# Value weights in quarters, split key joins and reordered attention scaling in an attention and mixture-of-experts layer on eight cores

## The chip, the cores and the metric

The program runs on the 8 cores of one Trainium2 chip, four to a die. Core b gets batch b of the input; the cores share nothing but the chip. The metric is the device time in microseconds (us) of the slowest core. All times of instructions below are those of core 7, the slowest in the profiled execution, counted from the start of its span.

## The reference

Per batch (2048 tokens x 1024 features):

```python
xn = _layernorm(x, axis=-1)
# attention, 16 heads of 64
qkv = xn @ w_qkv.T + b_qkv;  q = silu(q);  k = softmax(k, axis=tokens)
kv = einsum('bhnd,bhne->bhde', k, v);  out = einsum('bhnd,bhde->bhne', q, kv)
out = layernorm(out, ln_g, ln_b) * sigmoid(gate_mlp(xn))
attn = out @ w_out.T + b_out
# experts: top 2 of 8, capacity 769 a batch
w = softmax(top2(xn @ Wr.T));  ffn = sum_k w_k * (xn @ We[expert_k])
return x + attn + ffn
```

## The kernel before

Five engines run programs of their own, in the order in which they are written; semaphores join them. Tokens go in 16 tiles of 128 (x tile t). The work goes in stages, and TensorE has the same order of stages.

**The V stage** (L853 to L874). For each x tile SyncE requests 512 KB (`load_x`, L234), VectorE takes its statistics (L528 to L531), ScalarE the root (L390), VectorE its reciprocal and the shift (L509, L514), ScalarE writes the normalised tile in bf16 to `qb` (L395), TensorE transposes it (8 matmuls against the identity, L859), and VectorE copies the result into `xT` (L519). VectorE's program is one loop over t: statistics of tile t, root of tile t, then the copy of tile t-1. A V unit (L872) is 8 matmuls of 512 columns; `V_UNITS` lists the units and `TURN_BEFORE[x]` says ahead of which unit x tile x is transposed. The first eight tiles run first against the left half of the value weights, then against the right half. ScalarE evicts each unit (L401), and normalises tile t three units ahead of the unit that its transposes precede. The value weights come from GpSimd's queue, where a transfer also turns f32 into bf16: the left half in two pieces (L282), the right half once x tile 5 has landed (L303), the key weights once x tile 15 has (L305, L307). SyncE requests x tiles 0 and 1, waits until the first piece of the weights has landed (L247), and then requests tiles 2 to 7; after tile 5 is normalised (L250) it stores each normalised tile and requests tile 8+t behind it.

**The key stage** (L880 to L935), 32 units u, four to each of 8 feature blocks f. In step u TensorE runs k(u) (8 matmuls of 512 columns, L888, once exp(u-3) is done), turns exp(u-2) (L897), and multiplies exp(u-3) with V (L907). VectorE takes the maximum of k(u) (L776), ScalarE the exponential (L425) and an eviction (L414). The blocks' four parts are joined on VectorE by `join_a` (u = 2 mod 4) and `join_b` (u = 3 mod 4): `join_b` waits for a small exponential of ScalarE (L430), makes the factors in four small instructions (L744 to L750) and adds up four products (L754 to L764), between maxima u and u+1. From u = 13 VectorE also works off the routing of the experts: `next(routing, None)` runs one segment of the generator `route`, in every step but u = 3 mod 4. Segment 7 (L589 to L596) ends with `h_v`; TensorE waits for it in step 23 (L928) and then counts positions (L928 to L933), whose result segment 9 waits for. Segments left over run in the next stage and end with one-hot tables (L706 to L717), for which TensorE waits (`tab_v`, L1049; matmuls L1052).

**The attention stage** (L1017 to L1047), steps s = 0 to 20, i = s-4. TensorE's step: a unit of q (L968), attention of tile i (L998, waits for `n_a`, that is, until tile i-1 has left its two banks), a gate half (L957), a second unit of q, transposes of the scaled tile i-1 (L1011, `turn_z`, waits for `n_v`), a gate half. VectorE's step: statistics of attention tile i (L803 to L809), the product with the gate of tile i-1 (L817), then scaling and shift of tile i (L823, L826, which signals `n_v`) once ScalarE has normalised it (L472). GpSimd makes the inverse root in three small instructions (L331 to L335). From s = 15 gathered rows are turned for the experts (L949, copy L813), from s = 16 expert units (L984) take the place of the q units; q ends with step 15.

**The rest** is expert matmuls (L1073) and the output projection (L1098), untouched by the change.

```python
for t in range(NT + 1):        # VectorE, V stage
    if t == 8: x_turned(7)
    if t < NT: ...             # statistics and root of tile t
    if 1 <= t and t != 8: x_turned(t - 1)
```

## Time and profile before

| | |
|---|---|
| median of 3 runs | 557.46 us (556.47 to 558.16) |
| profiled execution, own time | 558.33 us |
| its span on core 7 | 556.6 us |
| spans of the other cores | 551.0 to 555.0 us |
| TensorE matmuls busy | 476.9 us, 86% of the span |
| VectorE, ScalarE, GpSimd busy | 251.0, 202.4, 161.3 us |
| share of the chain that ended last | TensorE 49%, VectorE 14%, issue 14%, DMA 12%, ScalarE 6% |

The span is the time from the first to the last instruction of a core; the rest of the 558.33 us lies around it. "Busy" is the time in which an engine executes; matmuls are pipelined, so their busy time runs over a little into the next one's, and the pace of matmuls is read from the starts. The chain follows the last instruction back, at each step to what released it.

### The profile page before, as it was taken

What the parts mean: (1) busy time and instruction counts of PE and PEld (TensorE: products, weight loads), DVE (VectorE), ACT (ScalarE), POOL (GpSimd) and SP (SyncE); (2) the same over time, 40 slices, a digit from 0 to 9 for tenths busy, and PEclk for the clock granted to TensorE, in tenths of its full rate; (3) what the DMA queues carried; (4) which work ended last, traced back from release to release, by engine and by line L of the source; (5) the groups of instructions that cost most, each with busy time, mean ns of one, the idle gap of its engine ahead of it and who ended that gap; (6) DMA issues with size and microseconds to landing.
All of it is one profiled execution on the core that took longest, in us unless ns stands there. A gap on an engine that the chain in (4) does not pass through costs nothing.

```text
span 556.6 us, 9650 instructions; the slowest of 8 cores (551.0 to 556.6 us)
## 1 busy us (share of the span) xinstructions
PE 476.9 (86%) x2916; PEld 234.7 (42%) x2916; DVE 251.0 (45%) x498; ACT 202.4 (36%) x350; POOL 161.3 (29%) x228
## 2 busy tenths in 40 slices
PE   1489999999897888989888789999999979986994
PEld 1244554445453354445445444444444434432331
DVE  4464631246767665656557611111111101084687
ACT  3265654444454425556545522222222222100000
POOL 3000300007001303334545431142222644363461
PEclk9899999999988889999989999999999998998998
DMA  9799999646996953878897953299435796579997
GB/s 154 228 168 323 244 229 198 183 131 83 154 165 95 142 86 47 111 105 116 114 151 116 203 142 112 95 197 200 132 118 165 203 166 130 165 220 306 339 275 245
DMA packets 43615, 94.00 MB, mean 169 GB/s; under 512 B 6832, under 2 KB 10928, under 8 KB 43568
## 3 DMA queue, kind: packets, MB, share of 16 engines
q0 software_dynamic: 22992, 45.37, 49.9%
q1 hardware_dynamic: 17008, 43.79, 24.0%
q10 hardware_dynamic: 3568, 4.24, 2.3%
q8 instruction: 28, 0.46, 0.4%
q14 instruction: 19, 0.16, 0.1%
HBM read 96.78 MB, written 22.81 MB: 215 GB/s over the span
## 4 chain that ended last, share of the span: by engine, by line
PE 49%; DVE 14%; issue 14%; DMA 12%; ACT 6%; POOL 3%; DVEq 1%; ACTq 0%; SPq 0%; POOLq 0%
PE ps L1073 16%; PE ps L888 9%; PE ps L872 9%; DMA big<-eo_d,sl_i 5%; PE ps L968 3%; ACT qb L454 3%; DMA big<-x_tm 3%; PE ps L984 2%; DMA qb<-xs_d,tok_i 2%; DMA big<-wv_t 2%; ACT nb L472 2%; PE ps L916 1%; DVE xT L817 1%; DVE st L803 1%; PE ps L907 1%
## 5 line engine op out<-in xcount | busy, mean ns | idle before, releaser
L1073 PE MATMUL ps<-wk,xgt 128*128 x496 | 113.3, 382 | 7.2 <-ACT qb L454 5.5
L454 ACT ACTIVATE qb<-ps,wsl 128x512 bf16<-128x512 f32 x78 | 53.6, 688 | 115.5 <-PE ps L1073 99.4
L829 DVE COPY xgt<-pb 128x1024 bf16<-128x1024 bf16 x33 | 22.8, 691 | 129.7 <-PE pb L949 125.8
L1073 PEld LDWEIGHTS ps<-wk,xgt 128*128 128x128 bf16 x496 | 48.5, 98 | 62.5 <-issue 13.8
L1098 PE MATMUL ps<-big,xT 128*128 128x512 bf16 x256 | 60.4, 388 | 4.9 <-DVE big L848 4.9
L872 PE MATMUL ps<-big,xT 128*128 128x512 bf16 x256 | 61.0, 394 | 2.4 <-DMA big<-wv_t 2.3
L888 PE MATMUL ps<-xT,big 128*128 128x512 bf16 x256 | 62.8, 391 | 0.0
L968 PE MATMUL ps<-xT,big 128*128 128x512 bf16 x256 | 60.7, 384 | 0.0
L351 POOL DMA_INDIRECT qb<-xs_d,tok_i x31 | 30.2, 974 | 70.3 <-PE pb L949 68.4
L230 POOL DMA_DIRECT2D wk<-we x64 | 35.4, 591 | 43.9 <-PE ps L888 40.8
L1098 PEld LDWEIGHTS ps<-big,xT 128*128 128x128 bf16 x256 | 23.9, 99 | 36.9 <-issue 12.2
L872 PEld LDWEIGHTS ps<-big,xT 128*128 128x128 bf16 x256 | 25.1, 101 | 31.3 <-issue 6.0
L472 ACT ACTIVATE nb<-ps,rs 128x512 bf16<-128x512 f32 x32 | 23.1, 773 | 41.5 <-POOL rs L335 41.5
L888 PEld LDWEIGHTS ps<-xT,big 128*128 128x128 bf16 x256 | 24.0, 100 | 31.2 <-issue 9.1
L968 PEld LDWEIGHTS ps<-xT,big 128*128 128x128 bf16 x256 | 24.2, 99 | 25.4 <-issue 1.8
L984 PE MATMUL ps<-wk,xgt 128*128 128x512 bf16 x128 | 31.1, 391 | 2.3 <-ACT qb L443 2.3
L949 PE MATMUL pb<-ident_b,qb 128*128 128x128 bf16 x312 | 23.8, 219 | 10.5 <-DMA qb<-xs_d,tok_i 3.2
L776 DVE TENSOR_REDUCE nmx<-ps 128x1 f32<-128x512 f32 x32 | 21.9, 690 | 23.3 <-PE ps L888 21.6
L425 ACT ACTIVATE big<-ps,nmx 128x512 bf16<-128x512 f32 x32 | 22.0, 687 | 27.3 <-DVE nmx L776 27.2
L949 PEld LDWEIGHTS pb<-ident_b,qb 128*128 128x128 bf16 x312 | 18.2, 97 | 26.0 <-issue 25.9
L859 PE MATMUL pb<-ident_b,qb 128*128 128x128 bf16 x128 | 11.4, 241 | 19.3 <-ACT qb L395 19.3
L375 POOL DMA_INDIRECT big<-eo_d,sl_i x16 | 15.3, 958 | 40.2 <-DVE big L839 18.4
(184 smaller groups left out, 581.2 us busy)
## 6 DMA issues: line engine op xcount, KB each, us to landing
big<-x_tm SPq DMA_DIRECT2D x32, 512.0 KB, 10.2
wk<-we POOLq DMA_DIRECT2D x64, 256.0 KB, 10.3
eo_d<-qb SPq DMA_DIRECT2D x39, 256.0 KB
big<-x_fm SPq DMA_DIRECT2D x8, 1024.0 KB, 10.2
xs_d<-qb SPq DMA_DIRECT2D x16, 256.0 KB, 11.5
y<-big SPq DMA_DIRECT2D x16, 256.0 KB
y<-big ACTq DMA_DIRECT2D x16, 256.0 KB
big<-wk_t POOLq DMA_DIRECT2D x2, 1024.0 KB, 29.2
```

The lines of the kernel that those rows point to most:

```text
L230: g.dma_start(out=wk8[k][:, 1024 * e:1024 * (e + 1)], in_=we[e][128 * k:128 * (k + 1), :]).then_inc(ld_w[e], 16)
L351: g.indirect_dma_start(out=qb[:, n % 4, :], out_offset=None, in_=xs_d, in_offset=bass.IndirectOffsetOnAxis(ap=tok_i[:, ORDER[n]:ORDER[n] + ...
L454: a.activation(qb[:, 4 + n % 4, 512 * h:512 * (h + 1)], bank(expert_bank(2 * n + h)), AF.Copy, scale=wsl[:, ORDER[n]:ORDER[n] + 1]).then_i ...
L472: m = a.activation(nb[:, i % 2, 512 * h:512 * (h + 1)], bank(4 + h), AF.Identity, bias=rs2[:, i % 2, 3:4], scale=rs2[:, i % 2, 1:2])
L829: v.tensor_copy(xgt[:, m % 2, :], bank_t(6 + m % 2)).then_inc(tg_v, 1)
L872: i = t.matmul(bank(n % 4), xT[:, k, 128 * x:128 * (x + 1)], wstrip(2, h)[:, k, :], start=(k == 0), stop=(k == KC - 1))
L888: i = t.matmul(bank(u % 3), big[:, k, 3072 + 128 * f:3072 + 128 * (f + 1)], xT[:, k, 512 * c:512 * (c + 1)], start=(k == 0), stop=(k == KC ...
L949: i = t.transpose(bank_t(6 if n <= 4 else 6 + n % 2)[:, 128 * k:128 * (k + 1)], qb[:, n % 4, 128 * k:128 * (k + 1)], ident_b[:])
L968: m = t.matmul(bank(n % 3), big[:, k, 7168 + 128 * f:7168 + 128 * (f + 1)], xT[:, k, 512 * c:512 * (c + 1)], start=(k == 0), stop=(k == KC ...
L984: m = t.matmul(bank(expert_bank(2 * n + h)), xgt[:, n % 2, 128 * k:128 * (k + 1)], wk8[k][:, 1024 * b + 512 * h:1024 * b + 512 * (h + 1)], ...
L1073: m = t.matmul(bank(expert_bank(2 * n + h)), xgt[:, n % 2, 128 * k:128 * (k + 1)], wk8[k][:, bass.ds(at, 512)], start=(k == 0), stop=(k == ...
L1098: m = t.matmul(bank((m2 + 4) % 8), xT[:, k, 128 * x:128 * (x + 1)], big[:, k, 512 * h:512 * (h + 1)], start=(k == 0 and x < 8), stop=(k == ...
```

## The change

- The value weights come in three transfers on GpSimd's queue: columns 0 to 255 at the start, columns 256 to 511 once x tile 4 has landed, columns 512 to 1023 once x tile 7 has. The V units of the first eight x tiles are cut to match: 8 units of 256 columns, 8 more, then 8 of 512. There are 40 units in place of 32 (`VU`), and `TURN_BEFORE` is moved to suit.
- SyncE requests x tiles 0 to 7 one behind the other, without the wait for the weights, and waits for 8 normalised tiles, not 6, before the stores and the next requests.
- `join_b` is cut in two: its four small instructions stay at u = 3 mod 4, the four products (`join_c`) move to u = 0 mod 4, behind that step's maximum. Routing segments run in every step but u = 0 mod 4. TensorE's logits transposes move from step 15 to 14, the position counts from step 23 to 22, ScalarE's exponential for the routing weights from 23 to 21.
- In the attention stage VectorE scales and shifts tile i-1 behind the statistics of tile i, ahead of the gate product of tile i-1. TensorE transposes tile i-1 behind the second gate half, not ahead of it.

```diff
@@ -28,8 +28,10 @@
 ORDER = STATIC + list(range(E, NTILE))
 W_QUARTERS = [(e, j) for e in (3, 2, 4, 5, 6) for j in range(4)]
 
-V_UNITS = [(t, 0) for t in range(8)] + [(t, 1) for t in range(8)] + [(t, h) for t in range(8, NT) for h in range(2)]
-TURN_BEFORE = [0, 0, 1, 2, 3, 4, 5, 6, 12, 14] + [16 + 2 * (t - 10) for t in range(10, NT)]
+V_UNITS = ([(t, 0, 256) for t in range(8)] + [(t, 256, 256) for t in range(8)] + [(t, 512, 512) for t in range(8)]
+           + [(t, lo, 512) for t in range(8, NT) for lo in (0, 512)])
+VU = len(V_UNITS)
+TURN_BEFORE = [0, 0, 1, 2, 3, 4, 5, 6, 20, 22] + [24 + 2 * (t - 10) for t in range(10, NT)]
 ROUTER_AT = {u: k for k, u in enumerate((3, 4, 5, 6, 7, 9, 10, 12))}
 
 
@@ -242,12 +244,9 @@
                 s.dma_start(out=fm(k), in_=x_fm[128 * k:128 * (k + 1), :].rearrange("p (s n) -> p s n", s=2)
                             ).then_inc(ld_fm[k % 4], 16)
 
-            load_x(0)
-            load_x(1)
-            s.wait_ge(ld_wv[0], 16)
-            for t in range(2, 8):
+            for t in range(8):
                 load_x(t)
-            s.wait_ge(xn_a, 6)
+            s.wait_ge(xn_a, 8)
             for t in range(8):
                 store_x(t)
                 load_x(8 + t)
@@ -278,9 +277,10 @@
         def gpsimd_program(g):
             g.iota(jp[:], [[1, 128]], base=0, channel_multiplier=-1,
                    allow_small_or_imprecise_dtypes=True).then_inc(cst_jp, 1)
-            for j in range(2):
-                g.dma_start(out=wstrip(2, 0)[:, 4 * j:4 * j + 4, :],
...
-                            in_=cc(wv_t)[:, 4 * j:4 * j + 4, 0:512]).then_inc(ld_wv[j], 16)
+            def load_wv(q, lo, hi):
+                g.dma_start(out=big[:, :, 2048 + lo:2048 + hi], in_=cc(wv_t)[:, :, lo:hi]).then_inc(ld_wv[q], 16)
+
+            load_wv(0, 0, 256)
             g.memset(eps_sb[:], EPS)
             g.memset(ones_b[:], 1.0)
             g.memset(wr_z[:], 0.0)
...
@@ -299,8 +299,10 @@
             g.wait_ge(cst_g, 1)
             g.dma_start(out=eo_d[ZROW:ZROW + 1, :], in_=kv_sb[0:1, :, :].rearrange("p c e -> p (c e)")
                         ).then_inc(st_z, 16)
-            g.wait_ge(ld_x[5], 16)
-            g.dma_start(out=wstrip(2, 1), in_=cc(wv_t)[:, :, 512:1024]).then_inc(ld_wv[2], 16)
+            g.wait_ge(ld_x[4], 16)
+            load_wv(1, 256, 512)
+            g.wait_ge(ld_x[7], 16)
+            load_wv(2, 512, 1024)
             g.wait_ge(ld_x[7], 32)
             g.dma_start(out=big[:, :, 3072:3584], in_=cc(wk_t)[:, :, 0:512]).then_inc(ld_wk[0], 16)
             g.dma_start(out=bv_rep[:], in_=bv.broadcast_to([128, D])).then_inc(ld_bvr, 16)
@@ -396,11 +398,11 @@
                              scale=rs[:, t:t + 1]).then_inc(xn_a, 1)
 
             def v_evict(n):
-                t, h = V_UNITS[n]
+                t, lo, width = V_UNITS[n]
                 a.wait_ge(v_pe, n + 1)
-                a.activation(vtile(t)[:, 512 * h:512 * (h + 1)], bank(n % 4), AF.Copy).then_inc(v_a, 1)
-
-            for n in range(-3, KU):
+                a.activation(vtile(t)[:, lo:lo + width], bank(n % 4, 0, width), AF.Copy).then_inc(v_a, 1)
+
+            for n in range(-3, VU):
                 for t in range(NT):
                     if TURN_BEFORE[t] - 3 == n or (n == -3 and TURN_BEFORE[t] == 0):
                         normalise(t)
@@ -421,14 +423,14 @@
                     if u >= 4:
                         a.wait_ge(te_pe, u - 3)
                     if u == 0:
-                        a.wait_ge(v_pe, KU)
+                        a.wait_ge(v_pe, VU)
                     a.activation(expk(u), bank(u % 3), AF.Exp, bias=nmx[:, u:u + 1],
                                  accum_out=sme[:, u:u + 1]).then_inc(ex_a, 1)
                 if u >= 7 and u % 4 == 3:
                     f = (u - 7) // 4
                     a.wait_ge(cm_v, f + 1)
                     a.activation(cb[:, 8:12], cb[:, 0:4], AF.Exp, bias=cb[:, 4:5]).then_inc(sc_a, 1)
-                if u == 23:
+                if u == 21:
                     a.wait_ge(w0_v, 1)
                     a.activation(rf[:, 13, 32:48], rf[:, 13, 16:32], AF.Exp).then_inc(w0_a, 1)
 
@@ -748,18 +750,20 @@
                 v.reciprocal(cb[:, 17:18], cb[:, 16:17]).then_inc(dd, 1)
                 v.wait_ge(dd, n + 3)
                 v.tensor_scalar(cb[:, 20:24], cb[:, 8:12], cb[:, 17:18], None, op0=ALU.mult).then_inc(dd, 1)
+
+            def join_c(f, n):
+                kb = bank(4 + f % 2)
                 v.wait_ge(kv_pe, 4 * f + 4)
-                v.wait_ge(dd, n + 4)
-                kb = bank(4 + f % 2)
+                v.wait_ge(dd, n)
                 v.scalar_tensor_tensor(acc[:, 0, :], kb[:, 0:128], cb[:, 20:21], bv_rep[:, 128 * f:128 * (f + 1)],
                                        op0=ALU.mult, op1=ALU.add).then_inc(dd, 1)
-                v.wait_ge(dd, n + 5)
+                v.wait_ge(dd, n + 1)
                 v.scalar_tensor_tensor(acc[:, 1, :], kb[:, 128:256], cb[:, 21:22], acc[:, 0, :],
                                        op0=ALU.mult, op1=ALU.add).then_inc(dd, 1)
-                v.wait_ge(dd, n + 6)
+                v.wait_ge(dd, n + 2)
                 v.scalar_tensor_tensor(acc[:, 0, :], kb[:, 256:384], cb[:, 22:23], acc[:, 1, :],
                                        op0=ALU.mult, op1=ALU.add).then_inc(dd, 1)
-                v.wait_ge(dd, n + 7)
+                v.wait_ge(dd, n + 3)
                 for s in (slice(0, 64), slice(64, 128)):
                     i = v.scalar_tensor_tensor(kv_sb[s, f, s], kb[s, 384 + s.start:384 + s.stop],
                                                cb[s, 23:24], acc[s, 0, s], op0=ALU.mult, op1=ALU.add)
...
@@ -770,7 +774,7 @@
             n += 1
             v.wait_ge(dd, n)
             v.tensor_tensor(ws[:], ws16[:, 0:E], ws16[:, E:2 * E], ALU.add).then_inc(ws_v, 1)
-            for u in range(KU + 4):
+            for u in range(KU + 5):
                 if u < KU:
                     v.wait_ge(k_pe, u + 1)
                     v.tensor_reduce(nmx[:, u:u + 1], bank(u % 3), AX.X, ALU.max, negate=True).then_inc(mx_v, 1)
@@ -779,11 +783,14 @@
                     v.wait_ge(st_z, 16)
                 if u >= 7 and u % 4 == 3:
                     join_b((u - 7) // 4, n)
-                    n += 7
+                    n += 4
+                if u >= 8 and u % 4 == 0:
+                    join_c((u - 8) // 4, n)
+                    n += 3
                 if u >= 6 and u % 4 == 2:
                     join_a((u - 6) // 4, n)
                     n += 1
-                if 13 <= u < KU and u % 4 != 3:
+                if 13 <= u < KU and u % 4 != 0:
                     next(routing, None)
 
             for s in range(NSTEP + 1):
...
@@ -811,6 +818,12 @@
                     turned = s - 15
                     v.wait_ge(tg_pe, turned + 1)
                     v.tensor_copy(xgt[:, turned % 2, :], bank_t(6 if turned <= 4 else 7)).then_inc(tg_v, 1)
+                if 1 <= i:
+                    v.wait_ge(n_a, i)
+                    v.tensor_tensor(nb[:, (i - 1) % 2, :], nb[:, (i - 1) % 2, :], g_rep[:], ALU.mult).then_inc(dd, 1)
+                    n += 1
+                    v.wait_ge(dd, n)
+                    v.tensor_tensor(nb[:, (i - 1) % 2, :], nb[:, (i - 1) % 2, :], b_rep[:], ALU.add).then_inc(n_v, 1)
                 if i >= 1:
                     v.wait_ge(tz_pe, i)
                     v.wait_ge(ga_a, 2 * i)
@@ -818,12 +831,6 @@
                         xT[:, :, 128 * (i - 1):128 * i], gt[:, (i - 1) % 2, :].rearrange("p (c n) -> p c n", c=KC),
                         1.0, bank_t(6).rearrange("p (c n) -> p c n", c=KC),
                         op0=ALU.add, op1=ALU.mult).then_inc(z_v, 1)
-                if 0 <= i < NT:
-                    v.wait_ge(n_a, i + 1)
-                    v.tensor_tensor(nb[:, i % 2, :], nb[:, i % 2, :], g_rep[:], ALU.mult).then_inc(dd, 1)
-                    n += 1
-                    v.wait_ge(dd, n)
-                    v.tensor_tensor(nb[:, i % 2, :], nb[:, i % 2, :], b_rep[:], ALU.add).then_inc(n_v, 1)
             for m in range(6, NTILE):
                 v.wait_ge(tg_pe, m + 1)
                 v.tensor_copy(xgt[:, m % 2, :], bank_t(6 + m % 2)).then_inc(tg_v, 1)
...
@@ -859,21 +866,17 @@
                         i = t.transpose(bank_t(6 + x % 2)[:, 128 * k:128 * (k + 1)],
                                         qb[:, x % 8, 128 * k:128 * (k + 1)], ident_b[:])
                     i.then_inc(tx_pe, 1)
-                x, h = V_UNITS[n]
+                x, lo, width = V_UNITS[n]
                 t.wait_ge(tx_v, x + 1)
-                if h == 0:
-                    t.wait_ge(ld_wv[0], 16)
-                    t.wait_ge(ld_wv[1], 16)
-                else:
-                    t.wait_ge(ld_wv[2], 16)
+                t.wait_ge(ld_wv[lo // 256], 16)
                 if n >= 4:
                     t.wait_ge(v_a, n - 3)
                 for k in range(KC):
-                    i = t.matmul(bank(n % 4), xT[:, k, 128 * x:128 * (x + 1)], wstrip(2, h)[:, k, :],
-                                 start=(k == 0), stop=(k == KC - 1))
+                    i = t.matmul(bank(n % 4, 0, width), xT[:, k, 128 * x:128 * (x + 1)],
+                                 big[:, k, 2048 + lo:2048 + lo + width], start=(k == 0), stop=(k == KC - 1))
                 i.then_inc(v_pe, 1)
             t.wait_ge(wr_v, 1)
-            t.wait_ge(v_a, KU)
+            t.wait_ge(v_a, VU)
             for k in range(KC):
                 i = t.matmul(bank(3)[:, 0:16], ones_b[:], wr_b[:, k, 0:16], start=(k == 0), stop=(k == KC - 1))
             i.then_inc(ws_pe, 1)
@@ -918,12 +921,12 @@
                                      start=(k == 0), stop=(k == KC - 1), tile_position=(0, 32 * c),
                                      skip_group_check=True)
                     i.then_inc(rt_pe, 1)
-                if u == 15:
+                if u == 14:
                     t.wait_ge(lg_v, 1)
                     for j in range(4):
                         i = t.transpose(bank(3)[:, 128 * j:128 * (j + 1)], rf[:, j, :], ident_f[:])
                     i.then_inc(lg_pe, 1)
-                if u == 23:
+                if u == 22:
                     t.wait_ge(h_v, 1)
                     t.matmul(bank(3)[:, 0:128], ltri_b[:], hbf[:], start=True, stop=False, skip_group_check=True)
                     for d in range(1, NT):
...
@@ -1041,10 +1044,10 @@
                         m.then_inc(g1_pe, 1)
                 else:
                     expert_half_static(s - 16, 1)
+                if 0 <= i < NT:
+                    gate_half(i, 1)
                 if i >= 1:
                     turn_z(i - 1)
-                if 0 <= i < NT:
-                    gate_half(i, 1)
                 if s == 3:
                     t.wait_ge(tab_v, 2)
                     for k2 in range(2):
```

TensorE's first instructions, around the transposes of x tile 7 (L859 before, L866 now; the V units are L872 and L875). Before:

```order
L859 MATMUL pb<-ident_b,qb 128x128 x8
L872 MATMUL ps<-big,xT 128x512 x8
L859 MATMUL pb<-ident_b,qb 128x128 x8
L872 MATMUL ps<-big,xT 128x512 x48
L859 MATMUL pb<-ident_b,qb 128x128 x8
```

Now:

```order
L866 MATMUL pb<-ident_b,qb 128x128 x8
L875 MATMUL ps<-big,xT 128x256 x8
L866 MATMUL pb<-ident_b,qb 128x128 x8
L875 MATMUL ps<-big,xT 128x256 x80
L875 MATMUL ps<-big,xT 128x512 x32
```

Between the transposes of two x tiles stands a unit of 256 columns where one of 512 stood, and behind those of tile 7 there are 10 units of 256 columns and 4 of 512 before tile 8's turn comes, where 6 of 512 stood.

VectorE in the key stage, from maximum 20 to maximum 22 (maximum: L776 before, L780 now; the products of the join: L754 to L764, now L758 to L768). Before:

```order
L776 TENSOR_REDUCE nmx<-ps 128x1 [waits k_pe]
L581 SCALAR_TENSOR_TENSOR rf<-rf 128x128
L583 TENSOR_REDUCE rf<-rf 128x16 [waits rr]
L585 TENSOR_TENSOR rf<-rf 128x128 [waits rr]
L586 TENSOR_TENSOR rf<-rf 128x16
L776 TENSOR_REDUCE nmx<-ps 128x1 [waits rr,k_pe]
L589 SCALAR_TENSOR_TENSOR rf<-rf,iota_e 128x128
L592 TENSOR_REDUCE rf<-rf 128x16 [waits rr]
L594 TENSOR_TENSOR rf<-rf 128x128 [waits rr]
L596 TENSOR_TENSOR hbf<-rf 128x128 [waits rr]
L776 TENSOR_REDUCE nmx<-ps 128x1 [waits k_pe]
```

Now:

```order
L780 TENSOR_REDUCE nmx<-ps 128x1 [waits rr,k_pe]
L758 SCALAR_TENSOR_TENSOR acc<-ps,cb,bv_rep 128x128 [waits kv_pe,dd]
L761 SCALAR_TENSOR_TENSOR acc<-ps,cb,acc 128x128 [waits dd]
L764 SCALAR_TENSOR_TENSOR acc<-ps,cb,acc 128x128 [waits dd]
L768 SCALAR_TENSOR_TENSOR kv_sb<-ps,cb,acc 64x64 [waits dd]
L768 SCALAR_TENSOR_TENSOR kv_sb<-ps,cb,acc 64x64
L780 TENSOR_REDUCE nmx<-ps 128x1 [waits k_pe]
L591 SCALAR_TENSOR_TENSOR rf<-rf,iota_e 128x128
L594 TENSOR_REDUCE rf<-rf 128x16 [waits rr]
L596 TENSOR_TENSOR rf<-rf 128x128 [waits rr]
L598 TENSOR_TENSOR hbf<-rf 128x128 [waits rr]
L780 TENSOR_REDUCE nmx<-ps 128x1 [waits k_pe]
```

The products stood ahead of maximum 20 and stand behind it now, where segment 6 stood; segment 6 stands ahead of it. Segment 7, which ends with the instruction for which TensorE waits (L596, now L598), stays behind maximum 21.

VectorE in the attention stage, one step (statistics L803 to L809, now L810 to L816; gate product L817, now L830; scaling and shift L823 and L826 in both). Before:

```order
L803 BN_STATS st2<-ps 128x6 [waits at_pe]
L804 BN_STATS st2<-ps 128x6
L809 BN_AGGR mv2<-st2 128x2 [waits dd,n_a]
L817 SCALAR_TENSOR_TENSOR xT<-gt,pb 128x8x128 [waits tz_pe,ga_a]
L823 TENSOR_TENSOR nb<-nb,g_rep 128x1024 [waits n_a]
L826 TENSOR_TENSOR nb<-nb,b_rep 128x1024 [waits dd]
```

Now:

```order
L810 BN_STATS st2<-ps 128x6 [waits at_pe]
L811 BN_STATS st2<-ps 128x6
L816 BN_AGGR mv2<-st2 128x2 [waits dd,n_a]
L823 TENSOR_TENSOR nb<-nb,g_rep 128x1024 [waits n_a]
L826 TENSOR_TENSOR nb<-nb,b_rep 128x1024 [waits dd]
L830 SCALAR_TENSOR_TENSOR xT<-gt,pb 128x8x128 [waits tz_pe,ga_a]
```

Scaling and shift stand ahead of the gate product and belong to the tile before the one whose statistics precede them.

## Rows read from the trace of the kernel before

**Rows 1.** The chain that ended last, V stage: start us, us, what.

```profile
1.62 9.50 DMA big<-wv_t
...
41.72 10.36 PE ps L872 x48
52.08 0.45 PE pb L859 x8
```

**Rows 2.** Timeline, V stage: start us, us, engine, line, op, tiles, [idle before <-releaser].

```profile
8.78 0.68 DVE L528 BATCH_NORM_STATS2 st<-big 128x6 f32<-128x512 f32 x1
...
16.25 3.47 PE L872 MATMUL ps<-big,xT 128*128 128x512 bf16 x8 [2.34 <-DMA big<-wv_t]
...
23.59 0.68 DVE L528 BATCH_NORM_STATS2 st<-big 128x6 f32<-128x512 f32 x1
...
24.66 1.01 PE L859 MATMUL pb<-ident_b,qb 128*128 128x128 bf16 x8 [4.95 <-ACT qb L395]
...
26.73 0.68 DVE L528 BATCH_NORM_STATS2 st<-big 128x6 f32<-128x512 f32 x1
...
36.90 0.68 DVE L528 BATCH_NORM_STATS2 st<-big 128x6 f32<-128x512 f32 x1
...
41.12 0.61 PE L859 MATMUL pb<-ident_b,qb 128*128 128x128 bf16 x8 [0.64 <-ACT qb L395]
...
61.24 0.87 POOL L305 DMA_DIRECT2D big<-wk_t  x1 [34.73 <-DMA big<-x_tm]
...
91.03 0.35 PE L878 MATMUL ps<-wr_b,ones_b 128*128 128x16 bf16 x8 [0.84 <-ACT big L401]
```

**Rows 3.** Busy time by stretch; the last three: granted clock, DMA share, GB/s.

```profile
12.00:14.00 2.00, 1.01 (x8) 0.78 (x8) 0.16 (x1) 0.75 (x1) 0.00 (x0) 1.00 1.11 135
...
20.00:22.00 2.00, 0.00 (x0) 0.00 (x0) 1.47 (x3) 0.00 (x0) 0.00 (x0) 1.00 1.02 322
22.00:24.00 2.00, 0.00 (x0) 0.00 (x0) 1.33 (x5) 1.13 (x2) 0.00 (x0) 0.72 0.87 291
```

**Rows 4.** The page, DMA issues: out<-in, engine, count, KB each, us to landing.

```profile
big<-wk_t POOLq DMA_DIRECT2D x2, 1024.0 KB, 29.2
```

**Rows 5.** Timeline, key stage, steps 20 to 24.

```profile
152.10 0.38 PE L897 MATMUL pb<-ident_b,big 128*128 128x128 bf16 x4 [2.19 <-ACT big L425]
...
152.78 3.49 PE L888 MATMUL ps<-xT,big 128*128 128x512 bf16 x8
...
153.99 0.29 DVE L596 TENSOR_TENSOR hbf<-rf 128x128 bf16<-128x128 f32 x1
...
156.38 0.69 DVE L776 TENSOR_REDUCE nmx<-ps 128x1 f32<-128x512 f32 x1 [1.10 <-PE ps L888]
...
156.56 0.22 PE L928 MATMUL ps<-hbf,ltri_b 128*128 128x128 bf16 x1
...
157.52 1.89 PE L888 MATMUL ps<-xT,big 128*128 128x512 bf16 x8
```

**Rows 6.** Timeline, TensorE at the end of the routing.

```profile
203.70 3.96 PE L1052 MATMUL ps<-big,qb 128*128 128x156 bf16 x32 [2.18 <-DVE big L717]
```

**Rows 7.** Timeline, attention stage, one step and TensorE in step 16.

```profile
219.46 1.45 ACT L472 ACTIVATE nb<-ps,rs 128x512 bf16<-128x512 f32 x2 [2.65 <-POOL rs L335]
...
221.01 0.69 DVE L823 TENSOR_TENSOR nb<-nb,g_rep 128x1024 bf16<-128x1024 bf16 x1 [1.78 <-ACT nb L472]
221.05 0.61 PE L998 MATMUL ps<-kv_sb,qb 128*128 128x128 bf16 x8 [1.26 <-ACT nb L472]
...
222.42 0.69 DVE L803 BATCH_NORM_STATS2 st<-ps 128x6 f32<-128x512 f32 x1
...
223.88 0.21 DVE L809 BATCH_NORM_AGGREGATE mv<-st 128x2 f32<-128x12 f32 x1 [0.17 <-DVE st L804]
...
225.79 1.45 ACT L472 ACTIVATE nb<-ps,rs 128x512 bf16<-128x512 f32 x2 [2.75 <-POOL rs L335]
...
285.30 3.19 PE L984 MATMUL ps<-wk,xgt 128*128 128x512 bf16 x8 [2.33 <-ACT qb L443]
```

2 lines of the change are left out of this document (1 added, 1 removed).

## The prediction

> **What bounds the kernel now.** I read the page first: TensorE is the busiest engine, but three stages hold waits of its own, and the change touches just these. So I read its timeline stage by stage.
>
> In the V stage a unit of 512 columns takes 1.73 us (10.36 for six) and the transposes of a tile 0.45 us [rows 1]. TensorE works without a gap from 41.12, the transposes of x tile 7, to the end of the stage at 90.2, 0.84 before the next row [rows 2]. Its start is set by others. The first piece of the weights lands 9.50 us after its request [rows 1], the second is in at 16.25, where the first unit starts [rows 2]. Tiles 2 to 7 are requested only at about 11.1; tile 2 is transposed at 24.66. From there a chain over VectorE and ScalarE sets the pace, one tile in 3.14 us (26.73 less 23.59); tile 7's statistics start at 36.90 and its transposes 4.2 us later [rows 2]. While that chain runs, TensorE has one unit to do for each tile.
>
> In the key stage VectorE is the late engine from step 16 on. TensorE waits 2.19 us for an exponential, and the k unit behind that wait takes 3.3 us (152.78 to the next row but one, less the transposes), which is the 1.2 GHz level where 1.73 is the 2.4 GHz one [rows 1, 5]. VectorE's load then runs on unbroken to the one-hot tables, for which TensorE waits 2.18 us [rows 6]. What VectorE loses between steps 20 and 36 therefore reaches the end.
>
> In the attention stage the step is 6.33 us (219.46 to 225.79), a ring over statistics, GpSimd, ScalarE and, between them, VectorE's scaling and shift: TensorE does attention at 221.05, while VectorE is at scaling (221.01) and can start the statistics only at 222.42 [rows 7].
>
> **The V stage.** Removed: SyncE's wait and 9.5 us of delay for tiles 2 to 7. Added: eight more units, eight more evictions. A unit of 256 columns should take half of 1.73, 0.87 us, as 128-column matmuls (0.45/8 = 0.056 us) and 512-column ones (0.216) keep nearly the ratio 1 to 4 [rows 1]. ScalarE's evictions are hidden behind them.
>
> The first unit now needs the quarter. It is requested at 1.62 as before, but with all eight tiles in the queues. The tiles write 4.19 MB at 291 to 322 GB/s, 13.0 to 14.4 us; the quarter writes 0.52 MB at the 135 GB/s at which the weights alone moved, 3.9 us, or 7.7 if its rows of half the length take as long each [rows 3]. The data flow from about 2.3. The DMA engines are busy throughout, so the last of the two lands between 19.2 (2.3 + 13.0 + 3.9) and 24.4 (2.3 + 14.4 + 7.7). The quarter has 1024 rows as the two halves had, more than the tiles have, and starts later: in even turns it is the last. I take **22.4**, nearer the late end. The Trainium skill (DMA: Bandwidth & Descriptors, section Specifications) has 512 bytes as the least transfer that runs at line rate, and the quarter's rows write just 512: by it the 3.9 would hold, a landing at about 19.9 and +1.5 for the stage; no row here shows pieces of that size. Meanwhile VectorE does tiles 0 to 3 and stops: its copy of tile 2 waits for transposes that stand behind the first unit.
>
> From there: the unit at the 1.2 GHz level, half of 3.47, is 1.74 us; from tile 2's transposes to tile 4's statistics 2.07 (24.66 to 26.73); three tiles at 3.14; 4.2 to the transposes of tile 7 [rows 2]. Sum 17.4, so these start at 39.8, 1.3 us earlier than 41.12. But TensorE has more left then. Six units were done before; now six half ones. Left are 10 units of 0.87, 24 of 1.73, nine transposes of 0.45 and about 0.15: 54.4 us, against 49.1 before. The stage ends at 94.2, **4.0 us later** (ends 0.8 and 6.0). In short, 5.2 us of matmuls lose their cover. The quarter would have to land by 18.4 to break even.
>
> Tiles 8 to 15 are requested 4 to 5 us later (eight normalised tiles, not six). This costs nothing: tile 8 is transposed some 16 us after tile 7. The key weights, requested when tile 15 is in (61.24), took 29.2 us in the median [rows 2, 4]; the first of them has slack, but some 5 us of it goes. The later two transfers of the value weights have over 10 us.
>
> **The key stage.** Moving the products behind the maximum gives maximum 20 some 0.7 us sooner and takes it back by maximum 21: VectorE has the same instructions between maxima 19 and 21. `h_v` therefore comes when it came, at 154.3 (153.99 + 0.29). TensorE waited for it after k(23); now it waits before k(23). Counts take 0.96 (157.52 less 156.56), so k(23) starts at 155.4 and not at 152.78, and ends at 157.1 at the 2.4 GHz level, 158.7 at 1.2 GHz. Maximum 23, at 156.38 before, moves by 1.0 or by 2.5 us [rows 5]. TensorE would idle about 1.5 us, do 0.45 of work and idle 2.2 more; after 2.19 it was at the low level, so I take **+2.5** (ends 0 and 3.5). One routing segment more runs in the loop, and one less behind it: zero, as VectorE does not pause in between. The logits' transposes (step 14, 0.4 us) and the exponential at 21 are early enough.
>
> **The attention stage.** Count from the start a of attention. Statistics start at a + 0.71, the aggregate 1.46 later, scaling 0.15 later, both together 1.5, and TensorE can transpose at a + 3.9. Before, those stood ahead and waited for nothing. Now the transposes (0.45) and the next q unit (1.73) come behind: next attention at a + 6.1, against 6.33 [rows 1, 7]. The ring over GpSimd and ScalarE alone would be 0.71 + 1.46 + 1.91 (223.88 to 225.79) + 1.45 + 0.14 = 5.7, but TensorE's order does not let it through. In three steps TensorE makes the gate's hidden layer too (L1039, 8 matmuls of 512 columns, 1.73), which fills the wait: 0.45 + 0.22 + 1.73 + 1.73 + 0.22 + 0.45 + 1.73 = 6.5, some 6.6. Tiles 0 to 10: 7 x (-0.23) + 3 x 0.3 = -0.7. In step 15 TensorE waited 2.33 for the last q eviction and then ran 3.19 for 1.73 [rows 7]; now that wait is about 1.2 and the clock stays full, -1.1 and -1.5, less 0.6 for the copy of the gathered rows, which stands ahead of the scaling: -2.0. The next three steps have that copy too: 3 x 0.4 = +1.2. The last transposes of the stage come 0.4 later. Sum **-1.1** (ends -2.5 and +1).
>
> **Sum:** 4.0 + 2.5 - 1.1 = +5.4 us. The later stages only shift. The profiled execution took 558.33, 0.9 over the median, so it would be 563.7; against the median of 557.46, **562.9**.
>
> **Rivals.** *B, the quarter passes the tiles.* If the engines let the weights' queue go ahead, the quarter lands about 11.1, as the first piece did [rows 1]. Then VectorE's chain never stops; it was at tile 1 at 8.78, reaches tile 7 at 8.78 + 6 x 3.14 = 27.6, transposes at 31.8, and the stage ends at 86.2, -4.0. With +2.5 and -1.1, -2.6 in all: 554.9. The point of decision, with the other terms, is a landing before 17.0. For it: the pieces moved at full rate when alone. Against: nothing in the trace shows one queue ahead of the other. The Trainium skill (DMA: Bandwidth & Descriptors, section Queues, rings and completion order) says that an engine takes turns between queues a packet of several descriptors at a time; by that rule larger packets on the weights' queue would give B.
>
> *C, the low clock stays.* Between tiles 3 and 7 TensorE idles 1.8 us in each 3.14 (less 0.87 and 0.45). If TensorE is at 1.2 GHz when tile 7 comes, that costs what it cost in step 23, 3.3 less 1.73, or 1.6; once more behind a second stall of the key stage, 1.6: +3.2, 566.1. For it, an idle stretch of 2.19 was followed by the low level; against, 1.26 in each attention step was not [rows 5, 7].
>
> *D, nearly nothing.* The quarter at 19.2 (+0.8), full clock after the counts (+1.0), attention -1.8: 557.5. For it, the quarter writes half as much as the two pieces did; against, every one of the three ends has to be met.
>
> **Chances.** A measurement of this kernel can tell about 0.3%, 1.7 us. Forecast 0.50 (559.3 to 565.5), B 0.20, C 0.13, D 0.17. B is the faster side, D the same, the rest slower: 0.20, 0.17, 0.63. Range: from 554.0, B with 0.9 off the key stage, to 567.0, C with the quarter 0.9 later.
>
> **What would show it.** First V unit at about 22, quarter last to land; tile 7's transposes near 40, with the stage's end near 94. A wait of TensorE for VectorE ahead of the counts in step 22, and maximum 23 later by 2 more than maximum 22. TensorE waiting for `n_v` ahead of L1014, with attention steps of 6.1 and 6.6, and a shorter wait in step 16. I am wrong if the first unit starts before 17, or if TensorE starts the counts without a wait.

## The result, and the profile after

The changed kernel took **569.53 us** (median of four runs, 568.95 to 570.8) against 557.81 for the kernel before (556.47 to 558.22): ratio 1.0217, 95% interval 1.0192 to 1.0243, about 12 us slower. The forecast was 562.9 with a range to 567.0. The direction was right and the size was not.

The profiled execution's slowest core is now core 3. Where a core is not named, numbers below are medians over the eight cores of one profiled execution, since the cores differ by 1.6 us (after) to 4.4 us (before) in when TensorE transposes tile 2. By stage:

| | before | after |
|---|---|---|
| first V unit | 16.5 | 24.3 |
| transposes of tile 7 | 40.4 | 41.4 |
| from there to the V stage's end | 49.1 | 54.8 |
| V stage ends | 89.5 | 96.2 |
| matmuls for the one-hot table start | 202.9 | 211.5 |
| attention of tile 0 | 208.4 | 215.4 |
| attention of tile 15 | 306.3 | 317.8 |

So the V stage gives 6.7 us, key stage and routing 1.9 up to the table, of which 1.6 are won back at once, and the attention stage, forecast as a gain of 1.1, costs 4.5.

The chain of waits of the kernel after, V stage (start us, us, what), has the quarter where [rows 1] have a piece that took 9.50:

```profile
1.62 22.80 DMA big<-wv_t
```

Its timeline, V stage (start us, us, engine, line, operation, tiles, and the idle time before with what ended it), answers to [rows 2]:

```profile
24.38 0.88 POOL L281 DMA_DIRECT2D big<-wv_t  x1 [5.80 <-DMA big<-x_tm]
...
24.55 1.86 PE L875 MATMUL ps<-big,xT 128*128 128x256 bf16 x8 [7.25 <-DMA big<-wv_t]
27.38 0.69 DVE L521 COPY xT<-pb 128x1024 bf16<-128x1024 bf16 x1 [6.13 <-PE pb L866]
...
29.41 1.04 PE L875 MATMUL ps<-big,xT 128*128 128x256 bf16 x8
...
41.65 0.61 PE L866 MATMUL pb<-ident_b,qb 128*128 128x128 bf16 x8 [1.67 <-ACT qb L397]
...
97.28 0.35 PE L881 MATMUL ps<-wr_b,ones_b 128*128 128x16 bf16 x8 [0.84 <-ACT big L403]
```

GpSimd's row at 24.38 is the request that waits for tile 7: tile 7 (in at 23.84) and the quarter (24.42) land within 0.6 us of each other. The two queues did share in about even turns: between 8 and 18 us the weights' queue moved 620 packets and the tiles' queue 661. VectorE stands still for 6.13 us at the copy of tile 2. From 27.38 on the chain has its old pace, and TensorE now idles 1.7 us ahead of each tile's transposes where it idled 0.6 to 1.0. The key weights are in when the V stage ends: the only wait ahead of the next stage is the 0.84 for ScalarE's eviction.

Busy time by stretch (the last three: granted clock, DMA share, GB/s), against [rows 3]:

```profile
2.00:4.00 2.00, 0.00 (x0) 0.00 (x0) 1.99 (x4) 0.00 (x0) 2.00 (x6) 1.00 0.75 165
...
6.00:8.00 2.00, 0.00 (x0) 0.00 (x0) 0.00 (x0) 0.00 (x0) 0.26 (x1) 1.00 0.86 220
...
12.00:14.00 2.00, 0.25 (x3) 0.28 (x4) 1.61 (x4) 1.38 (x2) 0.00 (x0) 1.00 1.07 305
...
22.00:24.00 2.00, 0.00 (x0) 0.00 (x0) 0.00 (x0) 0.59 (x1) 0.00 (x0) 1.00 1.26 171
```

Only the middle of the transfer came near the 291 to 322 GB/s that I had put in for the tiles; its start ran at 165 to 220 and its end at 171. The end is a tail: a transfer is cut into parts for the 16 DMA engines, and those of the quarter were in between 20.4 and 24.4.

Timeline, key stage, maxima 22 and 23, counts and the one-hot table, against [rows 5, 6]:

```profile
160.62 0.29 DVE L598 TENSOR_TENSOR hbf<-rf 128x128 bf16<-128x128 f32 x1
160.83 0.69 DVE L780 TENSOR_REDUCE nmx<-ps 128x1 f32<-128x512 f32 x1
161.06 0.22 PE L931 MATMUL ps<-hbf,ltri_b 128*128 128x128 bf16 x1 [2.30 <-DVE hbf L598]
...
162.01 3.35 PE L891 MATMUL ps<-xT,big 128*128 128x512 bf16 x8
165.47 0.69 DVE L780 TENSOR_REDUCE nmx<-ps 128x1 f32<-128x512 f32 x1 [3.56 <-PE ps L891]
...
211.82 2.35 PE L1055 MATMUL ps<-big,qb 128*128 128x156 bf16 x32 [1.07 <-DVE big L719]
```

Maximum 23 now comes 4.64 us behind maximum 22, where it came 2.18 behind: 2.5 later, as forecast. But TensorE waits only 1.07 us for the table and its 32 matmuls take 2.35 us at the 2.4 GHz level, where [rows 6] have 2.18 and 3.96.

Timeline, attention stage, one step (attention of tile 3 to the next) and the end of step 15, against [rows 7]:

```profile
234.36 0.61 PE L1001 MATMUL ps<-kv_sb,qb 128*128 128x128 bf16 x8
235.07 0.70 DVE L810 BATCH_NORM_STATS2 st<-ps 128x6 f32<-128x512 f32 x1 [0.88 <-PE ps L1001]
...
236.54 0.21 DVE L816 BATCH_NORM_AGGREGATE mv<-st 128x2 f32<-128x12 f32 x1 [0.17 <-DVE st L811]
236.67 0.67 DVE L823 TENSOR_TENSOR nb<-nb,g_rep 128x1024 bf16<-128x1024 bf16 x1
236.92 0.50 POOL L333 TENSOR_SCALAR rs<-mv 128x1 f32<-128x1 f32 x1 [2.29 <-DVE mv L816]
...
237.44 0.69 DVE L826 TENSOR_TENSOR nb<-nb,b_rep 128x1024 bf16<-128x1024 bf16 x1
237.57 1.00 POOL L335 TENSOR_TENSOR rs<-rs,mhalf 128x1 f32<-128x1 f32 x1
...
239.15 1.45 ACT L474 ACTIVATE nb<-ps,rs 128x512 bf16<-128x512 f32 x2 [2.64 <-POOL rs L337]
...
240.49 0.69 ACT L445 ACTIVATE qb<-ps,col_sb 128x512 bf16<-128x512 f32 x1
...
241.33 0.61 PE L1001 MATMUL ps<-kv_sb,qb 128*128 128x128 bf16 x8 [0.61 <-ACT qb L445]
...
292.41 0.61 PE L1014 MATMUL pb<-ident_b,nb 128*128 128x128 bf16 x8 [1.50 <-DVE nb L826]
...
294.51 2.73 PE L987 MATMUL ps<-wk,xgt 128*128 128x512 bf16 x8 [1.49 <-ACT qb L445]
```

Statistics start 0.71 us after attention, as meant. But ScalarE starts 4.79 us after attention, where 1.37 + 1.46 + 1.91 made 4.74 in [rows 7]: what the statistics win, GpSimd loses. All of GpSimd's operations on one tile (the view of the tile `rs`; min/median/max in ns):

```profile
L333 POOL TENSOR_SCALAR rs<-mv x16: 235/496/502, 218.2 to 320.7; 128x1 f32<-128x1 f32 x16
L335 POOL TENSOR_TENSOR rs<-rs,mhalf x16: 572/998/1057, 218.6 to 321.1; 128x1 f32<-128x1 f32 x16
```

In the kernel before, the same view has medians of 235 and 571 ns. The first operation is held up in tiles 1 to 10, the second in all but tile 0. From tile 11 on a copy out of PSUM stands ahead of the scaling on VectorE, and the first operation is back at 235 to 241. In the step above the first now ends just behind the scaling (237.42 and 237.34) and the second 0.44 us behind the shift (238.57 and 238.13).

### The profile page after: what moved, and what is told of

Same layout as the page of the kernel before. It is cut to its first block, busy times and chain, and to the rows that moved or that the text cites. A ratio compares the mean times of both kernels' runs of the same rounds, so it can differ in the third digit from the quotient of the medians.

```text
span 567.3 us, 9802 instructions; the slowest of 8 cores (562.3 to 567.3 us)
## 1 busy us (share of the span) xinstructions
PE 472.9 (83%) x2980; PEld 239.3 (42%) x2980; DVE 251.4 (44%) x498; ACT 204.9 (36%) x358; POOL 172.5 (30%) x228
## 4 chain that ended last, share of the span: by engine, by line
PE 49%; DVE 16%; issue 14%; DMA 12%; ACT 5%; POOL 3%; DVEq 1%; ACTq 0%; SPq 0%; POOLq 0%
PE ps L1076 16%; PE ps L875 9%; PE ps L891 7%; DMA big<-eo_d,sl_i 5%; PE ps L971 4%; DMA big<-wv_t 4%; ACT qb L456 3%; PE ps L987 3%; DMA big<-x_tm 2%; PE ps L1001 2%; DVE st L810 1%; PE ps L919 1%; DVE st L811 1%; PE pb L1014 1%; DMA qb<-xs_d,tok_i 1%
## 5 line engine op out<-in xcount | busy, mean ns | idle before, releaser
L1076 PE MATMUL ps<-wk,xgt 128*128 x496 | 111.9, 379 | 7.1 <-ACT qb L456 5.3
L875 PE MATMUL ps<-big,xT 128*128 128x512 bf16 (+1 forms) x320 | 59.7, 343 | 7.5 <-DMA big<-wv_t 7.2
L1101 PE MATMUL ps<-big,xT 128*128 128x512 bf16 x256 | 60.2, 388 | 6.0 <-DVE big L855 6.0
L232 POOL DMA_DIRECT2D wk<-we x64 | 35.4, 590 | 46.5 <-PE ps L891 41.8
L875 PEld LDWEIGHTS ps<-big,xT 128*128 128x128 bf16 x320 | 31.2, 100 | 30.5 <-issue 8.0
L1101 PEld LDWEIGHTS ps<-big,xT 128*128 128x128 bf16 x256 | 24.0, 99 | 37.8 <-issue 12.8
L474 ACT ACTIVATE nb<-ps,rs 128x512 bf16<-128x512 f32 x32 | 23.2, 777 | 43.7 <-POOL rs L337 40.9
L971 PEld LDWEIGHTS ps<-xT,big 128*128 128x128 bf16 x256 | 24.3, 99 | 25.7 <-issue 2.4
L780 DVE TENSOR_REDUCE nmx<-ps 128x1 f32<-128x512 f32 x32 | 22.1, 691 | 26.9 <-PE ps L891 25.0
L866 PE MATMUL pb<-ident_b,qb 128*128 128x128 bf16 x128 | 11.2, 238 | 22.0 <-ACT qb L397 22.0
L377 POOL DMA_INDIRECT big<-eo_d,sl_i x16 | 16.9, 1056 | 37.6 <-DVE big L846 18.7
```

Source lines behind the costliest of these rows:

```text
L232: g.dma_start(out=wk8[k][:, 1024 * e:1024 * (e + 1)], in_=we[e][128 * k:128 * (k + 1), :]).then_inc(ld_w[e], 16)
L474: m = a.activation(nb[:, i % 2, 512 * h:512 * (h + 1)], bank(4 + h), AF.Identity, bias=rs2[:, i % 2, 3:4], scale=rs2[:, i % 2, 1:2])
L875: i = t.matmul(bank(n % 4, 0, width), xT[:, k, 128 * x:128 * (x + 1)], big[:, k, 2048 + lo:2048 + lo + width], start=(k == 0), stop=(k == ...
L971: m = t.matmul(bank(n % 3), big[:, k, 7168 + 128 * f:7168 + 128 * (f + 1)], xT[:, k, 512 * c:512 * (c + 1)], start=(k == 0), stop=(k == KC ...
L1076: m = t.matmul(bank(expert_bank(2 * n + h)), xgt[:, n % 2, 128 * k:128 * (k + 1)], wk8[k][:, bass.ds(at, 512)], start=(k == 0), stop=(k == ...
L1101: m = t.matmul(bank((m2 + 4) % 8), xT[:, k, 128 * x:128 * (x + 1)], big[:, k, 512 * h:512 * (h + 1)], start=(k == 0 and x < 8), stop=(k == ...
```

## Experiments

Sixteen runs; e13 and e14 repeat e1 and e2 on another chip. Each ratio is against runs of the kernel before on the same chip. The first four take the change apart.

**e1_v_stage, e13_v_stage_again: the V stage of the change alone.** The diff is the part of the change for `V_UNITS`, `TURN_BEFORE`, the requests and the eviction.

> Only the V stage of the change (quarters, all eight tiles requested at once), key and attention stages as before. Theory P (the cost adds up by stage; the quarter lands last, near 24, and the half-width units lose their cover): first V unit at 24, transposes of tile 7 near 41.4, stage end near 96 against 89.5 in the median of the cores before, so +6.5 us in all, of the 11.9 of the whole change, and an attention step as before (6.4). Rival Q (the later arrival of tiles 8 to 15 and of the key weights disturbs the stages behind): more than +8, with a wait for a transfer ahead of the first key unit. Rival R (most of the cost is in the attention stage and grows only because the V stage is late): +3 or less.

**e2_key_stage, e14_key_stage_again: the key joins alone**, with counts, logits' transposes and exponential one step or two earlier.

> Only the key joins in two parts, with the counts a step earlier. Theory P: TensorE waits about 2.3 us ahead of the counts and max 23 comes 2.5 us later, the wait ahead of the one-hot table's matmuls starts some 2 us later than before, but these 32 matmuls then run in 2.35 us and not in 3.96, as the idle stretch ahead of them is shorter, so attention of tile 0 is 0.3 us later: total +0.3 (0 to +1). Rival (the forecast's own step, the delay reaches the end whole): +2.0 to +2.5, with the table's matmuls still at 3.9.

**e3_attention: the attention order alone**, on VectorE and TensorE.

> Only the attention stage's order: statistics ahead of scaling and shift on VectorE, the gate's second half ahead of the transposes on TensorE. Theory P (GpSimd's small operations on the statistics now run beside VectorE's scaling and shift, which read two operands in SBUF, and are held up by them): GpSimd's two first operations take 0.50 and 1.00 us, not 0.235 and 0.57, in nearly every tile; attention of tile 15 is 4.5 us later after attention of tile 0 than before (102.4, not 97.9): total +4.5. Rival (GpSimd is slow because of something that the later V stage brings, such as transfers or descriptors that fall beside it): GpSimd at 0.235 and 0.57 here, steps of 6.1 and the total 1 us below before.

**e4_x_at_once_halves: only the requests.**

```diff
-            load_x(0)
-            load_x(1)
-            s.wait_ge(ld_wv[0], 16)
-            for t in range(2, 8):
+            for t in range(8):
                 load_x(t)
-            s.wait_ge(xn_a, 6)
+            s.wait_ge(xn_a, 8)
```

> Before, with all eight tiles requested at once, but the value weights in the two pieces of before (1024 rows of 1 KB in all, where the quarter has 1024 rows of 512 bytes) and units of 512 columns. Theory S (what the landing takes is set by the number of rows, not by their bytes): the second piece lands near 24 as the quarter did; tile 7 is turned near 43 and 49.1 us follow, stage end near 92, +2.5 us. Rival T (bytes set it): it lands near 26.5, stage end 94.5 and +5. Either way the difference to the quarters is the cover that half-width units lose: 5.3 us for one landing.

Measured, with the two combinations that came later (in us: tile 7, what is behind it and the end of the V stage; last, attention of tile 0 to that of tile 15, as the median of the cores' own differences):

| run | ratio (95%) | tile 7 | behind | end | 0 to 15 |
|---|---|---|---|---|---|
| before | 1 | 40.4 | 49.1 | 89.5 | 98.1 |
| change | 1.0217 (1.0192 to 1.0243) | 41.4 | 54.8 | 96.2 | 102.6 |
| V stage | 1.0036 (1.0013 to 1.0059) | 41.8 | 54.8 | 96.6 | 97.7 |
| V stage again | 1.0071 (1.0046 to 1.0096) | 40.8 | 54.8 | 95.6 | 97.7 |
| key stage | 1.0031 (1.0010 to 1.0053) | 39.8 | 49.1 | 88.9 | 98.1 |
| key stage again | 1.0029 (1.0006 to 1.0053) | 39.7 | 49.1 | 88.8 | 98.0 |
| attention | 1.0103 (1.0065 to 1.0141) | 40.0 | 49.1 | 89.1 | 102.9 |
| requests only | 1.0090 (1.0055 to 1.0126) | 45.7 | 49.1 | 94.7 | 98.0 |
| V and key | 1.0116 (1.0091 to 1.0141) | 40.9 | 54.8 | 95.7 | 97.8 |
| key and attention | 1.0161 (1.0136 to 1.0186) | 40.1 | 49.1 | 89.1 | 102.7 |

The attention stage costs its 4.8 us alone, so the rival that blamed the late V stage is out. With whole-width units the 49.1 us behind tile 7 stay, with quarters they are 54.8, whenever the weights land. With the halves beside all the tiles, the first unit starts at 27.2, not at 24.3, though the number of rows is the same: bytes count, not rows alone. Two totals were not what I expected. The V stage alone ends 7.1 us later, as expected, but costs 2.0 us in all and not 6.5. The key stage alone has attention of tile 0 about 0.3 us later behind the V stage's end, as expected, and costs 1.7 in all and not 0.3; where the rest arises was not traced.

**e10_v_and_key and e15_key_and_attention: do the parts add up?**

> The whole change but for the attention stage, which is as before. Theory P (the parts add up): V stage alone gave +0.36% and key stage alone +0.31%, so +0.7%, +3.7 us (2.5 to 6); attention is then the larger part of the whole change, 8 of 12. Rival (the V stage's delay and the attention order cost more together than apart): this one at +6 or more would leave only 6 to the attention stage, which it cost alone.

> The V stage of the change alone, once more, on the same chip as the next two. Theory A (the parts add up, the first measurement of +2.0 was low): +4 to +5, which with 1.7 for the key stage gives the 6.4 of both. Rival (the delay is given back): +2 again, though the stage ends 7 us later; then one of the stages behind it is shorter by some 5 us in the trace.

> The key stage of the change alone, once more. Theory A: +1.7 again (1 to 2.5), with the table's matmuls starting 2 us later. Rival (it costs more than it did): +3 or more, so that the 6.4 of both come from here.

> The whole change but for the V stage. Theory A: 1.7 and 5.7 add up to +7.4, which leaves some 4.6 of the 12 for the V stage. Rival (the V stage cannot be told from the others by sums): below +5 or above +10.

In all they do: 1.16% for V and key and 1.03% for attention are 2.19%, the V stage's 0.36 or 0.71% and 1.61% for the rest are 1.97 or 2.32%, against 2.17%. The V stage's share stays loose. V and key together cost 6.4 us where I expected 3.7, past the 6 that I had given to the rival, and 1.16% is more than the 0.67% of e1 and e2; with the repeats it is 1.00%, within the intervals. Key and attention cost 8.9 where I expected 7.4. In us: some 6 to 7 for attention, 2 to 5 for the V stage, 1.6 or 1.7 for the key stage.

**e5_scale_waits: nothing of VectorE beside GpSimd.**

```diff
                     v.wait_ge(n_a, i)
+                    v.wait_ge(at_g, min(i + 1, NT))
                     v.tensor_tensor(nb[:, (i - 1) % 2, :], nb[:, (i - 1) % 2, :], g_rep[:], ...
```

> The attention order of the change, but VectorE's scaling also waits until GpSimd has finished its three operations on the same tile's statistics, so that nothing of VectorE's runs beside them. Theory P (scaling and shift hold GpSimd up): GpSimd's first two operations are back at 0.235 and 0.57 us in every tile. The step gets longer all the same, since scaling and shift now come behind them and TensorE's transposes and a q unit behind those: about 7.9 us, some 20 to 25 us in all. Rival (GpSimd is slow from the new order of TensorE, or because VectorE's statistics come sooner): 0.50 and 1.00 stay.

The tile `rs`, on GpSimd:

```profile
L331 POOL TENSOR_SCALAR rs<-mv x16: 228/235/242, 208.8 to 339.7; 128x1 f32<-128x1 f32 x16
L333 POOL TENSOR_TENSOR rs<-rs,mhalf x16: 567/572/576, 209.2 to 340.1; 128x1 f32<-128x1 f32 x16
```

GpSimd is back at its times with the order of the change on both engines, so the order itself is not what slows it. The whole took 592.21 us in one run, 38 more and not 20 to 25: steps of 8.0 to 9.8 us, longer than I had worked out.

**e6_extra_two_sbuf and e7_extra_psum: which VectorE operation holds GpSimd up.** Both add one operation with an unused result behind the aggregate of tiles 0 to 10 in the kernel before, with waits that keep the buffers safe:

```diff
                     v.bn_aggr(mv2[:, i % 2, :], st2[:, i % 2, :]).then_inc(at_v, 1)
+                    if i <= 10:
+                        v.wait_ge(at_v, i + 1)
+                        v.tensor_tensor(xgt[:, 1, :], g_rep[:], b_rep[:], ALU.mult).then_inc(extra_v, 1)
```

In e7 the last line is `v.tensor_copy(xgt[:, 1, 0:512], bank(5)).then_inc(extra_v, 1)`.

> The kernel before with one more VectorE operation behind the aggregate in tiles 0 to 10, in a place where VectorE idles 1 to 2 us: a product of two operands in SBUF (128x1024 bf16, 0.69 us), its result unused. Theory P: GpSimd's two first operations go from 0.235 and 0.57 to about 0.5 and 0.57 to 1.0, together 0.3 to 0.7 us more, and every step of tiles 0 to 10 gets longer by that: +3 to +7 us. Rival (an idle engine's time is free): GpSimd unchanged, 0 us.

> The same place and about the same length, but the added VectorE operation reads PSUM (a copy of 128x512 float32 out of the attention's bank), so that it has no operand in SBUF but its result. Theory P: GpSimd stays at 0.235 and 0.57, 0 us in all (within 0.3%). Rival (any work of VectorE beside GpSimd holds it up): 0.5 and up to 1.0 as with two operands in SBUF, +3 to +7 us.

Timeline of e6, then of e7:

```profile
236.47 0.69 DVE L814 TENSOR_TENSOR xgt<-g_rep,b_rep 128x1024 bf16<-128x1024 bf16 x1
236.54 0.71 POOL L332 TENSOR_SCALAR rs<-mv 128x1 f32<-128x1 f32 x1 [3.67 <-DVE mv L811]
237.09 1.22 DVE L823 SCALAR_TENSOR_TENSOR xT<-gt,pb 128x1024 bf16<-128x1024 bf16 x1
237.40 0.57 POOL L334 TENSOR_TENSOR rs<-rs,mhalf 128x1 f32<-128x1 f32 x1
```

```profile
236.84 0.69 DVE L814 CAST xgt<-ps 128x512 bf16<-128x512 f32 x1
236.91 0.23 POOL L332 TENSOR_SCALAR rs<-mv 128x1 f32<-128x1 f32 x1 [3.67 <-DVE mv L811]
237.29 0.57 POOL L334 TENSOR_TENSOR rs<-rs,mhalf 128x1 f32<-128x1 f32 x1
237.47 1.22 DVE L823 SCALAR_TENSOR_TENSOR xT<-gt,pb 128x1024 bf16<-128x1024 bf16 x1
```

Two operations of 0.69 us at the same place. The one with two operands in SBUF holds GpSimd's operation until it ends (0.71 for 0.23, in all eleven tiles) and costs 1.0102 (1.0062 to 1.0142). The one that reads PSUM leaves it at 0.23 and costs nothing, 0.9995 (0.9968 to 1.0023). The gate's product (1.22 us, one operand in SBUF and one in PSUM) runs beside GpSimd's second operation in e6 and leaves it at 0.57 too. The Trainium skill says just this (SBUF — State Buffer, section Who interferes with whom): a VectorE instruction with two SBUF inputs contends with a GpSimd instruction that reads SBUF, and the second one waits for all of the first; one with at most one such input, outside certain fast modes, does not. By that rule the trace agrees, and a forecast that had asked where scaling and shift land would have had this cost.

**e11_quarter_then_tiles: landing or cover?** The V stage of the change with the wait ahead of tiles 2 to 7 put back.

> The V stage of the change alone, but tiles 2 to 7 wait for the first quarter as they waited for the first piece before, so that the quarter is not the last to land. Theory C (what costs is the cover: six half-width units are done ahead of tile 7's transposes where six whole ones were, 5.3 us): quarter in before 11, first unit at 14 or 15 and not at 24.7, tile 2 turned at 22 to 24, tile 7 near 38 to 40, 54.8 us behind it, stage end 93 to 95 against 89.5, +3 to +5 at the stage's end. Rival (what costs is the late landing alone): stage end at 89.5 or before.

Timeline of core 3:

```profile
14.04 1.91 PE L873 MATMUL ps<-big,xT 128*128 128x256 bf16 x8
18.73 1.01 PE L864 MATMUL pb<-ident_b,qb 128*128 128x128 bf16 x8 [2.78 <-ACT qb L400]
...
34.46 0.61 PE L864 MATMUL pb<-ident_b,qb 128*128 128x128 bf16 x8 [1.67 <-ACT qb L400]
...
90.09 0.34 PE L879 MATMUL ps<-wr_b,ones_b 128*128 128x16 bf16 x8 [0.84 <-ACT big L406]
```

In the median the first unit starts at 14.6, tile 2 is turned at 19.9 and tile 7 at 35.7, 4.7 us ahead of the kernel before. The stage still ends at 90.5, 1.0 later, for 54.8 us follow. The whole is 0.9993 (0.9969 to 1.0017). An early quarter buys 4.7 us for tile 7 and the missing cover takes 5.7. I had expected tile 7 at 38 to 40 and the stage's end at 93 to 95, and was some 3 us too late with both.

**e8, e9, e12, e16: giving TensorE work while the chain runs.** Each takes other requests and an order of units that mixes right-half units in.

> The kernel before with another V stage: the first quarter of the value weights requested alone with tiles 0 and 1, the second quarter and the right half right behind it on the same queue, tiles 2 to 7 when the first quarter is in, right-half units of tiles 0 to 2 already between the left-half units of tiles 4 to 7, and the key weights requested when tile 11 is in. Theory C (TensorE lacks work while VectorE's chain paces it, and the chain starts with the landing of tile 2): quarter in at 7, tile 2 turned at 20.5, tile 7 at 37, right half in by 29, stage end 83 to 85 against 89.5: 5 us less in all. Rival (the transfers take the gain back: tiles 2 to 7 are slowed by 1.5 MB of weights beside them): tile 2 turned at 24 or later, stage end 87 or later, 0 to -2 us.

Tile 2 was turned only at 28.6: all weights were requested at the start, and on core 3 tile 2 landed 11.6 us after its request, where it took 3.5 in e11. The stage ends at 91.1, the rival's side, though only 44.0 us follow tile 7. Ratio 0.9978 (0.9955 to 1.0001).

> The kernel before, with all eight tiles requested at once and ahead of the weights: the left half of the value weights (its two pieces) when tile 0 is in, the right half when tile 3 is in; tiles 0 to 3 are turned ahead of the first unit, and right-half units of tiles 0 to 2 stand between left-half units; the key weights when tile 11 is in. Theory C (VectorE's chain has to start early and run through, and TensorE needs two units for each tile of the chain, 3.9 us against 3.14): chain starts near 7 and reaches tile 7 by 30, left half in by 21, stage end 81 to 84 against 89.5 before, 5 to 7 us less in all. Rival (the transfers set the pace, as in the run with both halves beside the tiles): left half in only at 26, stage end 87 to 88, and 1 to 2 us less in all.

The first unit started only at 28.8 and the stage ended at 91.7, later than either side had it, 1.0023 (1.0003 to 1.0042). The chain did start early, but broke (VectorE, core 3):

```profile
34.65 0.17 DVE L508 RECIPROCAL rs<-sd 128x1 f32<-128x1 f32 x1 [9.63 <-ACT sd L389]
```

VectorE waits 9.63 us for ScalarE, which has an eviction of a unit in its order ahead of that tile's root, and the unit waits for the weights.

For e12:

```diff
+V_UNITS = ([(t, 0) for t in range(4)] + [(4, 0), (0, 1), (5, 0), (1, 1), (6, 0), (2, 1), (7, 0)]
+           + [(t, 1) for t in range(3, 8)] + ...)
+TURN_BEFORE = [0, 0, 1, 2, 3, 5, 7, 9, 12, 14] + ...
-            g.wait_ge(ld_x[5], 16)
+            g.wait_ge(ld_x[2], 16)
-            g.wait_ge(ld_x[7], 32)
+            g.wait_ge(ld_x[3], 32)
```

> The kernel before with its own order of requests, but the right half of the value weights requested when tile 2 is in (not tile 5), and right-half units of tiles 0 to 2 between the left-half units of tiles 4 to 7; key weights when tile 11 is in. Theory C: TensorE's waits of 1.0, 0.8 and 0.6 us ahead of the transposes of tiles 5 to 7 are filled, stage end 87 to 88 against 89.5, 1 to 2.5 us less in all. Rival (the right half beside tiles 3 to 7 delays these): the same end of the stage or a later one.

Tile 7 is turned at 41.8, 44.0 us follow, and the stage ends at 85.8, earlier than the 87 to 88 expected: 0.9933 (0.9907 to 0.9958), 3.7 us and not 1 to 2.5.

For e16, the quarters of the change, with tiles 2 to 7 requested when the first quarter is in, the second quarter behind tile 2 and the right half behind tile 4:

```diff
+V_UNITS = ([(0, 0, 256), (1, 0, 256), (2, 0, 256), (3, 0, 256), (0, 256, 256), (1, 256, 256), (4, 0, 256),
+            (2, 256, 256), (3, 256, 256), (5, 0, 256), (4, 256, 256), (5, 256, 256), (6, 0, 512), (0, 512, 512),
+            (7, 0, 512)] + [(t, 512, 512) for t in range(1, 8)] + ...)
+TURN_BEFORE = [0, 0, 1, 2, 3, 6, 9, 12, 18, 20] + ...
```

> Quarters as in the change, but with their cover given back: the first quarter requested with tiles 0 and 1, the others when it is in, the second quarter when tile 2 is in, the right half when tile 4 is in, and units of the second quarter and the right half between those of the first as soon as they can be there; key weights when tile 11 is in. Theory C (landing early is worth what it says once TensorE has other units to fill in): tile 2 turned near 20, no wait of TensorE over 0.5 us from tile 4's transposes on, stage end near 84.5 against 85.8 with halves and 89.5 before: -5 us in all. Rival (more and smaller transfers and units take it back): stage end at 86 or later, -3 us or less.

Core 3, timeline:

```profile
27.96 1.91 PE L875 MATMUL ps<-big,xT 128*128 128x256 bf16 x16 [1.43 <-DMA big<-wv_t]
29.70 0.61 PE L866 MATMUL pb<-ident_b,qb 128*128 128x128 bf16 x8
30.15 2.78 PE L875 MATMUL ps<-big,xT 128*128 128x256 bf16 x24
32.77 0.61 PE L866 MATMUL pb<-ident_b,qb 128*128 128x128 bf16 x8
...
36.25 0.61 PE L866 MATMUL pb<-ident_b,qb 128*128 128x128 bf16 x8 [0.25 <-ACT qb L402]
```

From tile to tile it is 3.07 and 3.48 us, now with three quarter units in each and a wait of 0.25 at most. This is the fastest of all: **547.9 us**, 0.9894 (0.9871 to 0.9917). Its stage ends at 86.3, later than my 84.5; a wait of 1.43 us for the second quarter, in the first row, is in that. By the stage's end it is the rival's case, by the total my theory's. The stage's end gives 3.2 of the 5.9 us. More is won behind it: from there to attention of tile 0 it takes 2.7 us less, 1.6 of them in the table's matmuls, and from attention of tile 15 to the last stage 3.1 less. These are against the one profiled execution of the kernel before, on a chip where it took 3.3 us more, so they do not add up to the 5.9.

## Why the prediction was right or wrong

**The quarter's landing, 22.4: mis-sized.** The first unit started at 24.3 (24.55 on core 3), 1.9 later, at the late end of 19.2 to 24.4. That it lands last held, but not because it has more rows than the tiles: these have 1024 too, of 4 KB each. Its rows began only at 7.6 us, 5 us behind the first of the tiles', which in even turns makes it the last. What failed is the rate: 291 to 322 GB/s for the tiles held only in the middle, and the second quarter, requested at 17.66, moved beside the end of the first, which the sum leaves out. The rows themselves were not slow: in the last stretch 552 packets of the weights' queue took 65 ns each, where the 292 of before, with 1 KB each and alone (8 to 10 us), took 122. So they took half as long, which is the 3.9 us and not the 7.7 of the sum. The Trainium skill (DMA: Bandwidth & Descriptors, section Specifications) has 512 bytes as the least transfer that runs at line rate. The trace agrees in that these rows took no longer for each byte than rows of 1 KB; the landing at 19.9 that the prediction drew from it did not come.

**17.4 us to tile 7, 54.4 behind it: right.** 17.1 and 54.8. The end's delay, +4.0 forecast, is 6.7 in the median. That is 1.9 from the landing; 0.7 is the choice of core 7, whose stage ended 0.7 us later than the median core's.

**Tiles 8 to 15 and key weights at nothing: right.** The V stage then ends with no wait for them.

**Key stage +2.5: right up to the table, wrong at the end.** Maximum 23 came 2.5 later and the table 1.9 later. The step that failed is "What VectorE loses between steps 20 and 36 therefore reaches the end". The table's matmuls won back 1.6 us by clock, so 0.3 us reached attention of tile 0. Alone the part costs 1.6 to 1.7 us in all.

**Attention -1.1: wrong in sign, and most of the miss.** It was +4.5. The failed step is the ring "0.71 + 1.46 + 1.91 + 1.45 + 0.14": it took 1.91 us from the aggregate to ScalarE out of a trace in which VectorE does nothing there that reads two operands in SBUF. The change puts scaling and shift exactly there, and the 1.91 became 2.61 (239.15 less 236.54). With it the ring is 6.37, more than the 6.1 of TensorE's order. By the median steps: plain ones 6.26 and 6.38 (6.22 and 6.34 before) against the 6.1 forecast, those with the gate's hidden layer 6.75 as before, those up to tiles 4 and 8 6.96 where they were 6.49 (attention of every fourth tile also waits for an eviction of q, which stands behind ScalarE's normalisation: the rows at 240.49 and 241.33), the ones behind them 6.38 where they were 5.75. In all +2.3 up to tile 11 where I had -0.7. Step 15, forecast at -2.0, gave nothing (9.57 for 9.52): TensorE did wait 1.49 and not 2.33, but ahead of it the transposes now wait 1.50 us for the shift (the row at 292.41), and the expert unit behind it still ran below the 2.4 GHz level (2.73 us). The last three steps took 0.6 more each, not 0.4. What this order would give with an undisturbed GpSimd is open: e5 shows GpSimd back at its times, but has a wait of its own.

**Sum.** Forecast +5.4, measured about +12. Attention is 5.6 of the gap, landing and core choice 2.6, and the key stage takes 2.2 off; together 6.0 of the 6.5. With the 1.7 us that the key stage costs alone, in place of 0.3, it would be 7.4, so the split is good to about 1.4 us.

**Rivals.** B (the quarter passes the tiles) fell with the first unit at 24. C (low clock through the chain) fell: a unit of 256 columns, 1.86 in the timeline at 24.55, is 1.04 from 29.41 on. D fell. None of them had a mechanism for the attention stage, which is what let the range end at 567.

**What was given back.** The V stage alone ends 7.1 and 6.1 us later but costs 2.0 and 3.9 in all. In part it is the table's clock; from attention of tile 15 to the last stage it took 166.2 and 165.9 us where it was 168.9. Waits for gathered rows there (3.21 us ahead of one tile on core 7 before, at most 1.7 with the V stage alone) fit that. Lateness is not what buys it: e10, e11 and e16, with value weights in quarters too, have 165.8 there, though their V stages end at 95.7, 90.5 and 86.3. The attention order costs something there in its turn: 168.6 in the whole change against 165.8 without it (e10), and 172.4 alone against 168.9. What quarters do to these waits is argued, not shown.

## What to carry to other kernels

Before an operation is moved beside another engine's chain, ask which operands it reads: the durations of small GpSimd operations hold only for the VectorE neighbours they had in the trace. An early landing is worth nothing if the units that fill the time get smaller with it: count TensorE's work for each tile of the chain that paces it. And where an engine's order is fixed, look at what stands ahead of the chain's next link on each queue, as ScalarE's eviction did in e9.

## What the runs showed of the hardware

A VectorE product of 0.69 us with two operands in SBUF stretched a GpSimd operation from 0.23 to 0.71 us each time (e6); a VectorE copy out of PSUM of the same length did not (e7).

TensorE's clock ahead of the one-hot table: over 18 profiled executions of 8 cores, in which TensorE waited between 0 and 2.6 us there, the 32 matmuls took 2.35 us in all 75 cases with a wait under 2.0, and 3.85 to 3.97 in 50 of the 69 with a longer one, the kernel before included (7 of its 8 cores). In all forty cases with the key joins split, where the wait was under 1.5, they took 2.35.

With all eight tiles and a quarter requested together, DMA moved 165 to 220 GB/s between 2 and 8 us and 305 at best. By 24.42, when the quarter was in, it had moved 5.15 MB on core 3, tiles, quarter and part of the second quarter; 305 GB/s throughout would be 16.9 us.
